# Gated attention on eight cores: a new order of projections, maxima and the last score units

**Profile.** How to read it: one execution, slowest core, us unless ns; L and a number is a source line. 1 busy time by engine, 2 the same in 40 slices (tenths; PEclk the granted TensorE clock), 3 DMA queues, 4 the chain that set the end, 5 groups by cost and what they waited for, 6 DMA issues and landing times. The chain is left out here.

```text
span 2322.4 us, 30864 instructions; the slowest of 8 cores (2310.0 to 2322.4 us)
## 1 busy us (share of the span) xinstructions
PE 1847.0 (80%) x11638; PEld 1015.5 (44%) x11638; DVE 1770.4 (76%) x1350; ACT 1149.0 (49%) x1995; POOL 1306.5 (56%) x636
## 2 busy tenths in 40 slices
PE   7896346878887878878887757388398999989998
PEld 3332134444444544444444432144133333368786
DVE  2899337999999999999999965678536776245666
ACT  3575344665657475756657520200113666644554
POOL 0243138999999999999999960122200111234663
PEclk9898659999999999999999989699687999999999
DMA  2377993443617171533527129566300000000000
GB/s 60 88 239 236 269 173 86 112 146 76 200 37 221 55 204 54 153 123 82 176 50 214 28 67 316 127 110 92 39 0 1 2 2 2 1 1 4 8 7 11
DMA packets 115778, 224.82 MB, mean 97 GB/s; under 512 B 44952, under 2 KB 51664, under 8 KB 115248
## 3 DMA queue, kind: packets, MB, share of 16 engines
q1 hardware_dynamic: 115632, 222.85, 36.4%
HBM read 151.81 MB, written 71.00 MB: 96 GB/s over the span
## 5 line engine op out<-in xcount | busy, mean ns | idle before, releaser
L714 POOL TENSOR_TENSOR b_hid<-b_hid,b_c_row 128x1024 f32<-128x1024 f32 x240 | 565.1, 2360 | 65.7 <-ACT b_carry L767 44.1
L860 PE MATMUL b_p_op<-b_diag_b,b_dtx_t 128*128 128x128 f32 x3072 | 400.1, 284 | 166.0 <-DVE b_hid L821 157.8
L860 PEld LDWEIGHTS b_p_op<-b_diag_b,b_dtx_t 128*128 128x128 f32 x3072 | 365.2, 195 | 330.3 <-DVE b_hid L821 184.0
L704 POOL TENSOR_TENSOR b_inp<-ahead_room,b_b_row 128x1024 f32<-128x1024 f32 x192 | 453.3, 2361 | 9.5 <-DMA b_b_row<-row_scratch 9.5
L899 PE MATMUL b_p_y<-b_hid,kept_ident 64*64 64x512 f32 x3072 | 374.1, 597 | 8.4 <-POOL b_hid L714 7.5
L821 DVE TENSOR_TENSOR_SCAN b_hid<-b_decay,b_carry,b_p_op 128x1024 f32<-128x1024 f32 x144 | 336.0, 2333 | 4.6 <-PE b_p_op L860 3.1
L821 DVE TENSOR_TENSOR_SCAN b_hid<-b_p_op,b_carry,b_inp 128x1024 f32<-128x1024 f32 x144 | 336.4, 2336 | 0.0
L767 ACT ACTIVATE b_carry<-b_hid 128x1 f32<-128x1 f32 x384 | 76.2, 199 | 340.0 <-DVE b_hid L821 336.2
L763 ACT ACTIVATE b_decay<-ahead_room,ahead_a_neg 128x1024 f32<-128x1024 f32 x192 | 217.6, 1134 | 0.0
L1597 DVE TENSOR_REDUCE g_part_max<-g_p_x 128x1 f32<-128x1024 f32 x128 | 153.9, 1216 | 82.5 <-PE g_p_x L1683 82.5
L763 ACT ACTIVATE b_p_op<-ahead_room,ahead_a_neg 128x1024 f32<-128x1024 f32 x192 | 211.7, 1103 | 0.2 <-issue 0.2
(11 more groups left out here) (210 smaller groups left out, 2622.9 us busy)
## 6 DMA issues: line engine op xcount, KB each, us to landing
b_c_row<-row_scratch SPq DMA_DIRECT2D x80, 512.0 KB, 15.1
b_b_row<-row_scratch SPq DMA_DIRECT2D x64, 512.0 KB, 15.0
xs_scratch<-a_xs SPq DMA_DIRECT2D x16, 768.0 KB, 6.6
dt_scratch<-a_dt SPq DMA_DIRECT2D x16, 768.0 KB, 7.3
dtx_scratch<-a_dtx SPq DMA_DIRECT2D x16, 768.0 KB, 6.2
ahead_room<-dt_scratch SPq DMA_DIRECT2D x24, 512.0 KB, 3.6
ahead_room<-dtx_scratch SPq DMA_DIRECT2D x24, 512.0 KB, 4.1
ahead_room<-xs_scratch SPq DMA_DIRECT2D x24, 512.0 KB
```

The lines of the kernel that those rows point to most:

```text
L704: pool.tensor_tensor(inp[:, turn % NI, :], dtx[:, g % 2, :], b_row[:, i, :], ALU.mult).then_inc(s["input_pool"], 1)
L714: pool.tensor_tensor(h, h, c_row[:, i, :], ALU.mult).then_inc(s["product_pool"], 1)
L860: mm = pe.matmul(p_op[:, u % NS, block_of(b)], dtx_t[:, g % 2, block_of(b)], diag_b[:, k, block_of(b)], start=True, stop=True)
```

**Starting point.**

| what | value |
|---|---|
| median of 3 runs | 2328.41 us (2324.50 to 2408.81) |
| the profiled execution | 2324.39 us |
| its span on the slowest core | 2322.4 us |
| spans of the eight cores | 2310.0 to 2322.4 us, granted TensorE clock 0.930 to 0.935 |
| PE, DVE, ACT, POOL busy over the span | 80%, 76%, 49%, 56% |
| PE MATMUL of the maxima (L1683) | 512 instructions, 148.6 us, mean 689 ns |
| PE MATMUL of the scores (L1698) | 512 instructions, 165.7 us, mean 642 ns |
| DVE reduction of the maxima (L1597) | 128 instructions, 153.9 us, mean 1216 ns |
| ACT exponentials (L1543) | 256 instructions, 139.1 us, mean 596 ns |

**Reference program.**

```python
def _L2_conv_ref(x, Wq, Wk, Wv, Wout):
    q = jnp.einsum('oc,bchw->bohw', Wq, x)
    k = jnp.einsum('oc,bchw->bohw', Wk, x)
    v = jnp.einsum('oc,bchw->bohw', Wv, x)
    B, Ci, H, W = k.shape
    kf = k.reshape(B, Ci, H * W)
    vf = v.reshape(B, Ci, H * W)
    beta = jnp.einsum('bchw,bcL->bLhw', q, kf)
    beta = jax.nn.softmax(beta, axis=1)
    out = jnp.einsum('bLhw,bcL->bchw', beta, vf)
    att = jax.nn.sigmoid(jnp.einsum('oc,bchw->bohw', Wout, out))
    return att * x + x

def reference(x, ...):
    x = _L0_conv_ref(x, ...)   # a Mamba block, forward and reversed
    x = _L1_conv_ref(x, ...)   # windows of three sizes
    x = _L2_conv_ref(x, L2_conv_Wq, L2_conv_Wk, L2_conv_Wv, L2_conv_Wout)
    x = _L3_conv_ref(x, ...)   # a second attention
    return x
```

**Patch.** The new list starts with one tile of queries and two of keys, goes on with the other keys and two tiles of queries, each followed by two maxima units, and brings the other queries and all values behind these, with six more maxima units. The last 22 score units are listed in pairs: the even one of a pair takes a PSUM slot, on which one exponential of 1024 columns works, the odd one takes two banks as before. The normalising, the addition and the multiplication of the last tile are done by VectorE. The rest of the diff, cut here, adds semaphores and lets the waits on slots, banks and the gate know of the new steps.

```diff
-    plan = []
-    early = 0
-    for t in range(NT + 2):
-        if t < NT:
-            plan += [("q", t), ("k", t)]
-        if t % 2 == 0 and t:
-            plan.append(("v", t // 2 - 1))
-        while early < min(MAX_T, (t - 1) // 2 * QB):
-            plan.append(("max", early))
-            early += 1
-    plan += [("max", k) for k in range(early, MAX_T)] + [("top", 0), ("turn", 0)]
-    for n in range(MAX_T - AHEAD, SPAN + 12):
+    LATE = MAXES - AHEAD
+    plan = [("q", 0), ("k", 0), ("k", 1)]
+    for i, e in enumerate([("k", t) for t in range(2, NT)] + [("q", 1), ("q", 2)]):
+        plan += [e, ("max", 2 * i), ("max", 2 * i + 1)]
+    plan += [("top", 0), ("q", 3), ("v", 0), ("turn", 0)]
+    for i in range(3):
+        plan += [("q", 4 + i), ("max", MAX_T + 2 * i), ("max", MAX_T + 2 * i + 1), ("v", 1 + i)]
+    plan.append(("q", NT - 1))
+    for n in range(SPAN + 12):
         k = n + AHEAD
         if k < MAXES:
             plan.append(("max", k))
-        if 0 <= n < SPAN:
+        if n < LATE:
             plan.append(("s", n))
+        elif n < SPAN and n % 2 == 0:
+            plan += [("s", n), ("s", n + 1)]
...
-            for t in range(NT):
+            for t in range(NT - 1):
                 cols = slice(t * TT, (t + 1) * TT)
                 pool.wait_ge(s["recip"], 2 * (t + 1))
...
+            def late_weights_of(n):
+                freed(act, s["weighed"], n, NP)
+                slot_filled(act, ("s", n))
+                act.activation(prob[:, n % NP, :], slot(("s", n)), ACT.Exp).then_inc(s["late"], 1)
...
-                elif what == "s":
+                elif what == "s" and n < LATE:
                     weights_of(n)
+                elif what == "s" and n % 2:
+                    weights_of(n)
+                    late_weights_of(n - 1)
...
+            def normalise_last():
+                t = NT - 1
+                dve.wait_ge(s["recip"], 2 * NT)
+                dve.wait_ge(s["raw"], NT)
+                dve.tensor_tensor(normed[:, t % 2, :, :], normed[:, t % 2, :, :],
+                                  recip[:, None, :].broadcast_to([128, 2, TT]), ALU.mult).then_inc(s["last_normed"], 1)
+
+            def finish_last():
+                t = NT - 1
+                cols = slice(t * TT, (t + 1) * TT)
+                dve.wait_ge(s["gate"], NT)
+                dve.tensor_scalar(normed[:, t % 2, :, :], normed[:, t % 2, :, :], 0.5, 1.5, ALU.mult, ALU.add
+                                  ).then_inc(s["last_factor"], 1)
+                dve.wait_ge(s["last_factor"], 1)
+                dve.tensor_tensor(x[:, :, cols], normed[:, t % 2, :, :], x[:, :, cols], ALU.mult).then_inc(s["last_out"], 1)
...
+                elif i % QB == 0 and h == 0:
+                    pe.wait_ge(s["bank_taken"], taken_at[("q", i // QB, 0)])
+                    pe.sem_inc(s["pe_go"], 1)
...
+            def late_scores(n):
+                key = ("s", n)
+                t, u = n // UNITS, n % UNITS
+                if u == 0:
+
+                    pe.wait_ge(s[f"max_row{t % 2}"], (t // 2 + 1) * 16 * G)
+                    pe.sem_inc(s["pe_go"], 1)
+                claim_slot(key)
+                for j in range(2):
+                    g = 2 * ((n + AHEAD + 1) % 2) + j
+                    kb = 2 * u + j
+                    mm = pe.matmul(slot(key)[:, j * TT:(j + 1) * TT], k4[rows(g), kb * 128:(kb + 1) * 128],
+                                   q4[rows(g), t * TT:(t + 1) * TT], start=True, stop=True,
+                                   tile_position=(DP * g, 0))
+                mm.then_inc(s["slot_filled"], 1)
```

More of the change, by code:

```diff
@@ L1432, in max_block, with in_slot @@
         return (k % QB, k // QB) if k < MAX_T else (k // PARTS, k % PARTS)
-    by_slot = [e for e in plan if e[0] in ("v", "max", "turn", "o")]
+    def in_slot(what, n):
+        return what in ("v", "max", "turn", "o") or (what == "s" and n >= LATE and n % 2 == 0)
+    by_slot = [e for e in plan if in_slot(*e)]
     slot_at = {e: i for i, e in enumerate(by_slot)}
-    drained_at = {e: i + 1 for i, e in enumerate(e for e in by_slot if e[0] != "o")}
+    drained_at = {e: i + 1 for i, e in enumerate(e for e in by_slot if e[0] not in ("o", "s"))}
+    late_at = {e: i + 1 for i, e in enumerate(e for e in by_slot if e[0] == "s")}
     by_bank = []
@@ L1440, in gated_attention @@
             by_bank.append((what, n, 0))
-        elif what == "s":
+        elif what == "s" and not in_slot(what, n):
             by_bank += [(what, n, 0), (what, n, 1)]
@@ L1473, in gated_attention @@
             "unit_row", "den_sel", "slot_filled", "slot_taken", "bank_filled", "bank_taken", "max", "max_t", "max_st",
-            "max_row0", "max_row1", "weighed", "o_sb", "raw", "recip", "normed", "gate", "factor", "out", "sp_go", "pe_go", "pool_go")}
+            "max_row0", "max_row1", "weighed", "o_sb", "raw", "recip", "normed", "gate", "factor", "out", "late", "last_normed", "last_factor", "last_out", "sp_go", "pe_go", "pool_go")}
         block = ctx.enter_context(nc.Block())
@@ L1563, in gate_of @@
             def gate_of(t):
-                act.wait_ge(s["normed"], t + 1)
+                if t < NT - 1:
+                    act.wait_ge(s["normed"], t + 1)
+                else:
+                    act.wait_ge(s["last_normed"], 1)
                 act.activation(normed[:, t % 2, :, :], normed[:, t % 2, :, :], ACT.Tanh, scale=0.5).then_inc(s["gate"], 1)
@@ L1630, in _ @@
                     invert(n, int(what[-1]))
+                    if what == "invert1" and n == NT - 1:
+                        normalise_last()
+                elif what == "gate" and n == NT - 1:
+                    finish_last()
         @block.tensor
@@ L1640, in claim_slot @@
                         pe.wait_ge(s["raw"], last[1] + 1)
+                    elif last[0] == "s":
+                        pe.wait_ge(s["late"], late_at[last])
                     else:
@@ L1700, in scores @@
                               tile_position=(DP * g, 0)).then_inc(s["bank_filled"], 1)
+            def late_scores(n):
[12 more added lines that the diff above has]
+                mm.then_inc(s["slot_filled"], 1)
             def weigh(n):
                 t, u = n // UNITS, n % UNITS
-                pe.wait_ge(s["bank_taken"], taken_at[("s", n, 1)])
+                if in_slot("s", n):
+                    pe.wait_ge(s["late"], late_at[("s", n)])
+                else:
+                    pe.wait_ge(s["bank_taken"], taken_at[("s", n, 1)])
                 if u == 0:
@@ L1757, in _ @@
                     scores_for_max(n)
+                elif what == "s" and in_slot(what, n):
+                    late_scores(n)
                 elif what == "s":
```

**Estimate beforehand.** The opening's steps were taken as bound by a TensorE that hardly idles. Savings of 23 us (opening), 10 (late pairs) and 1.5 (end), about 35 us off the path, gave 2293 us, range 2283 to 2309.

**Effect.** The edit saved 1.6% of the run time.

The changed kernel took 2295.28 us (median of 4 runs, 2292.59 to 2401.11) against 2328.66 us for the kernel before (4 runs): a ratio of 0.9843, 95% interval 0.980 to 0.9885. Run again beside the experiments it came to 2295.89 us against 2327.98 us, a ratio of 0.9856 (0.983 to 0.9883). It is 33 us faster, 1.5%.

The account below looks back on a forecast made before the run.

Parts of the forecast that it names:

- the opening: First projection to first score unit: two maxima units behind one projection were to take 50 us instead of 73.1, saving 23.
- late pairs: Late score units without maxima beside them: a pair on four row groups 2.5 us instead of 3.55, 10 us in all.
- the end: Last tile: multiplication from GpSimd (2.36 us) to VectorE (about 1.2), and a shorter addition, saving 1.5 us.
- middle: The 106 score units between the first and the late stretch: order and pace stay as they are, no saving.
- a step is about 2.9 us: In the opening, one projection (1.72 us) and two maxima units (1.14), bound by a TensorE that hardly idles; eight take 23.
- the three steps with values: Steps of the opening that also bring values: forecast at 12 us for the three.
- the turn and what stands with it: In the opening: top, turn, one projection and one group of values, forecast at 4 us together.
- a sum of 48: Opening's terms in us: first projections 7, eight steps 23, turn group 4, steps with values 12, last projection 2; taken as 50.
- The rival: Opening's clock doesn't hold: projections and maxima take double, a step is 5.6 us, the kernel near 2316; no separate chance given.

**Why the prediction was right, and which terms were off.**

**The outcome: 2293 us was forecast, 2295.28 measured.** The direction and the size held. The main cause is the new order of the opening: alone it made the stage 19.7 us shorter (345.5 to 325.8 us in the median of eight cores, 55.6 instead of 74.1 us for the opening). The late pairs alone made it 11.3 us shorter, the whole kernel 0.9935 of before (0.9897 to 0.9973). Together, and with the last tile on VectorE, the stage lost 31.7 us and the kernel 33 us; the difference lies within what the layers ahead of the stage vary by from run to run. That the sum came out within 2 or 3 us owes something to luck: the opening gave some 4 to 5 us less than forecast, and the late pairs, the end, a middle forecast at nothing, and those other layers gave most of it back.

**The opening, 23 us forecast, 17.6 measured in the median and 18.7 on the slowest cores.** The forecast said that TensorE loses its clock while maxima run alone and it waits for VectorE, and that projections put between the maxima keep both busy. The clock did come back with the new order: it was granted 0.76 before and 0.97 after, and TensorE was busy 64.59 us before and 49.56 after for the same matmuls. That the waits are what takes the clock away is not shown. In the old opening the low clock and maxima that run alone stand together in part of the trace (0.50 from 1750 to 1760 us, with TensorE busy for 7.20 of 10 us), but 0.70 was granted from 1730 to 1740 us, where TensorE had no idle time at all. The new opening has three waits of 1.56 us for VectorE, each longer than the 1.41 us of the first block of maxima in the old one, around which 0.81 was granted, and its clock stayed at 1.00 through them; projections stand between its maxima, and whether the idle time or the kind of work decides was not tried.

That the clock is a cause of the gain and not a mere companion was shown in the stage with small idle matmuls (32 rows, results never read) added to the old order behind its maxima units: the opening got shorter on all eight cores, by 3.6 us in the median and by 8.7 us on the slowest core, where the clock was 0.90 instead of 0.76, though it had more work. (The kernel's time, 2342.90 us once against a median of 2338.00, doesn't show it.) A larger idle matmul on all 128 rows, which made each of 22 maxima units 0.46 us longer than VectorE's pace, made the kernel slower (1.0022), but within that run two cores kept the full clock and went through the opening in 71 us where the six others took 81. From these two runs the old order at full clock would need 60 to 63 us, an estimate: with the large idle matmul a core at full clock took 70.0 us, of which 22 times the 0.46 us between its pace of 1.69 us per unit and VectorE's 1.23 go away; with the small one the slowest core took 54.8 us to the turn (the transposing of the first 16 units' maxima), and the six units left, at VectorE's pace, are some 8 more. So of the 18.7 us some 10 to 13 are the clock and 6 to 9 the overlap with VectorE, by estimate. Counted by TensorE alone the split looks different, 15.0 us less busy and 3.7 us less idle; by the same estimate, faster matmuls without more overlap would have meant longer waits.

**The step of it that failed in size: "a step is about 2.9 us".** A step is one projection and two maxima units. The eight steps took 3.32 us on average, 2.98 and 3.66 in turn. There are only two slots for the maxima, and both units are issued at once; in every other step the second one finds its slot still being reduced. The shorter step is TensorE's work alone, close to the forecast; the wait in the longer one, 0.68 us, was left out. In the three steps with values the same slots carry a third user, the transposed values, and these steps took 5.41 us each instead of 4, with TensorE waiting 1.56 us for VectorE in each and VectorE some 2.3 us for TensorE. These two terms came out 3.5 and 4.2 us above the forecast; the turn and what stands with it took 2.8 us instead of 4, so the opening measured 54.4 us against a sum of 48. The slots are read from the trace as the cause; no run had a third one.

**The late pairs, 10 us forecast, 11.2 measured.** The last 22 score units, listed two by two, were to use four row groups at once. Most pairs took 2.1 to 2.4 us against 2.5 forecast. Why it is faster was shown by putting both units of a pair on the same two row groups: the late stretch then took 38.9 us, not 32.2, against 43.4 before the change. So 6.7 us are matmuls that run beside each other on four row groups, and 4.5 us come with the rest of it: two score units and then two weighings in a row, and one wide exponential for two narrow ones, which the runs don't separate. The forecast put all of it on the row groups. The trace has the matmuls of the two units start 0.01 us apart on four row groups, and 0.96 us apart on two. ScalarE was rightly seen as just keeping up: it is busy 26.98 us of 33.8.

**The end, 1.5 us forecast, 1.7 measured.** The last tile's addition and multiplication moved to VectorE, with 1.23 and 0.69 us on VectorE for 2.34 and 1.04 on GpSimd. **The middle, nothing forecast, 1.3 us measured.** Its order did not change, but it now begins at a clock of 1.00 (first 6.3 us on the slowest core), where before its first 6.2 us on the slowest core ran at 0.50.

**The rival** was that the clock would not hold in the opening, with projections and maxima at double time. The traces show times near the double: a projection of the old opening took 3.78 us at 0.50 and 1.88 at 1.00, and with the full-height idle matmuls a maxima unit behind the turn took 2.08 us on core 0 and 1.13 on core 1. In the new order, on the slowest core, the clock held at 1.00 from 1706 us on, 9 us into the stage. In the old order with idle matmuls added the clock did fall late in the opening, to 0.50 in the last 6 us ahead of the first score unit, on six of eight cores with the large ones and on all eight with the small ones, so the risk was real. (The rival's step of 5.6 us is a little under the doubled sum of 1.72 and 1.14, 5.7, and the stage lasts 347 us on its slowest core, not 349; neither changes the forecast.)

**What to carry to other kernels.**

When TensorE waits for another engine in short turns, read its busy time times the granted clock in that stretch before counting the waits: here only 8.5 of 73.1 us were idle, but the work was worth 49 at full clock. Put work that needs no other engine between the units that do, in amounts that match the other engine's time per unit, and count the buffers as well as the engines, as a shared pair of slots cost some 7 us over the sum of TensorE's work (four waits of 0.68 us and three of 1.56). Where units use only a part of the array and stand alone, list two on different row groups back to back, and the things that follow them back to back too (here 2.26 us for two units instead of 3.55).

**What the runs showed that was not expected.**

The clock did not follow the idle time of a stretch. In the old opening it was 0.81 over a stretch with TensorE busy for 7.79 of 9.20 us, and 0.70 over one with 10.00 of 10.00; in the new one it stayed at 1.00 over 18.7 us with TensorE busy for 14.03. What else decides it was not tried.

The same program held or lost the clock from core to core: with the full-height idle matmuls, two of eight cores ran behind the turn at 1.69 us per unit and six at 3.16 (a granted clock of 1.00 and 0.88 over the opening on cores 1 and 0). All eight had the same pause of 0.99 us for the turn, so the pause alone does not decide it, and what does stays open.

A matmul that no one waits for was free on one row group and not on all four: on 128 rows a block of four maxima took 6.65 us instead of 4.73, on 32 rows 4.7 as without it.
